# Order of loads and stores in a 7x7 convolution, and of transforms and widenings in a patch filter

## The diff under test

In the 7x7 stage SyncE issues the load of tile t+3 ahead of the wait for tile t and of its store. The wait for `summed` goes, since `measured` comes after it; two semaphores are only counted up. In the last layer the inverse transforms and the widenings alternate in pairs of banks: the transforms in `ps_x` and the widenings in `ps_y` for the most part, `turn` writes `ps_x`, and two of the four widenings of the strip that is begun stand ahead of `output`. ScalarE's copies follow the same order.

```diff
@@ SyncE, 7x7 stage
                 if not first:
                     sp.wait_ge(y_stored[n], ...)
+                    nc.sync.sem_inc(may_load, 1)
...
                 for t in range(NT):
-                    sp.wait_ge(summed, (b * NT + t + 1) * NBL + SLOTS_PS)
-                    sp.wait_ge(measured, b * NT + t + 1)
-                    store(b, t)
                     nt = t + AHEAD
                     if nt < NT:
                         load(b, nt, first and nt < NS)
                     elif not last:
                         load(b + 1, nt - NT)
+                    sp.wait_ge(measured, b * NT + t + 1)
+                    nc.sync.sem_inc(may_store, 1)
+                    store(b, t)
@@ TensorE, last layer
                 if made:
                     pe.wait_ge(wide_scaled, n * 2 + 1)
                     go()
                     invert(ps_x, 0, 0)
-                    invert(ps_y, 0, 1)
-                    pe.wait_ge(grid_ready, n * GRIDS + 1)
-                    go()
-                    invert(ps_x, 0, 2)
+                    project(ps_y, 1, 0)
+                    for ct in range(1, CTS):
+                        pe.wait_ge(grid_ready, n * GRIDS + ct)
+                        go()
+                        invert(ps_x, 0, ct)
+                        pe.wait_ge(wide_ready, n * WIDES + NJ + ct)
+                        go()
+                        project(ps_y, 1, ct)
                 if begun:
                     pe.wait_ge(normed_ready, m + 1)
                     if made:
-                        pe.wait_ge(grid_ready, n * GRIDS + 2)
+                        pe.wait_ge(grid_ready, n * GRIDS + CTS)
                     go()
                     turn()
                 if made:
-                    pe.wait_ge(grid_ready, n * GRIDS + 3)
+                    pe.wait_ge(wide_ready, n * WIDES + NJ + CTS)
                     go()
-                    project(ps_x, 1, 0)
-                    if begun:
-                        pe.wait_ge(turned_ready, m + 1)
-                        go()
-                    project(ps_y, 1, 1)
-                    for j in range(2, NJ):
-                        pe.wait_ge(wide_ready, n * WIDES + NJ + j - 1)
-                        go()
-                        project(ps_y if j % 2 else ps_x, 1, j)
+                    project(ps_y, 1, CTS)
...
                     invert(ps_x, 1, 1)
-                    pe.wait_ge(grid_ready, n * GRIDS + 4)
+                if begun:
+                    if made:
+                        pe.wait_ge(grid_ready, n * GRIDS + CTS + 1)
+                    else:
+                        pe.wait_ge(spectrum_ready, m + 1)
                     go()
-                    invert(ps_y, 1, 2)
+                    project(ps_y, 0, 0)
+                if made:
+                    pe.wait_ge(grid_ready, n * GRIDS + CTS + 2)
+                    go()
+                    invert(ps_x, 1, 2)
+                if begun:
+                    pe.wait_ge(wide_ready, m * WIDES + 1)
+                    go()
+                    project(ps_y, 0, 1)
                 if ended:
...
                     output(ended[2])
                 if begun:
-                    for j in range(NJ):
-                        if j >= 2:
-                            pe.wait_ge(wide_ready, m * WIDES + j - 1)
-                        elif made:
-                            pe.wait_ge(grid_ready, n * GRIDS + 5 + j)
-                        else:
-                            pe.wait_ge(spectrum_ready, m + 1)
+                    if made:
+                        pe.wait_ge(grid_ready, n * GRIDS + GRIDS)
                         go()
-                        project(ps_y if j % 2 else ps_x, 0, j)
+                    project(ps_x, 0, 2)
+                    pe.wait_ge(wide_ready, m * WIDES + 2)
+                    go()
+                    project(ps_y, 0, 3)
```

More of the change, by code:

```diff
@@ L994, in depthwise_mish @@
         normalised = s.sem("normalised")
+        may_load = s.sem("may_load")
+        may_store = s.sem("may_store")
         may_normalise = s.sem("may_normalise")
@@ L1506, in turn @@
                         at = (k * NJ + j) * 2
-                        last = nc.tensor.matmul(ps_y[:, k, j * P:(j + 1) * P],
+                        last = nc.tensor.matmul(ps_x[:, k, j * P:(j + 1) * P],
                                                 normed[:, at:at + 2, :, :].rearrange("p a r c -> p (a r c)"),
@@ L1675, in turn_copy @@
                 nc.scalar.sem_inc(may_start, 1)
-                nc.scalar.activation(turned[:, :, :, :], ps_y[:, :, :].rearrange("p k (j c) -> p k j c", j=NJ), ACT.Copy
+                nc.scalar.activation(turned[:, :, :, :], ps_x[:, :, :].rearrange("p k (j c) -> p k j c", j=NJ), ACT.Copy
                                      ).then_inc(turned_ready, 1)
@@ L1769, in step @@
                 if made:
-                    grid_copy(made, ps_x, 0, 0)
-                    grid_copy(made, ps_y, 0, 1)
-                    grid_copy(made, ps_x, 0, 2)
+                    for ct in range(CTS):
+                        grid_copy(made, ps_x, 0, ct)
+                        wide_copy(made, ps_y, 1, ct)
                 if begun:
@@ L1775, in step @@
                 if made:
-                    for j in range(NJ):
-                        wide_copy(made, ps_y if j % 2 else ps_x, 1, j)
+                    wide_copy(made, ps_y, 1, CTS)
                 if ended:
@@ L1788, in step @@
                     grid_copy(made, ps_x, 1, 1)
-                    grid_copy(made, ps_y, 1, 2)
+                if begun:
+                    wide_copy(begun, ps_y, 0, 0)
+                if made:
+                    grid_copy(made, ps_x, 1, 2)
                     halo_copies(made)
                 if begun:
-                    for j in range(NJ):
-                        wide_copy(begun, ps_y if j % 2 else ps_x, 0, j)
+                    wide_copy(begun, ps_y, 0, 1)
+                    wide_copy(begun, ps_x, 0, 2)
+                    wide_copy(begun, ps_y, 0, 3)
             steps(act, step)
```

## What the kernel has to compute

```python
# layer 2: one 7x7 kernel for all channels, then mish
y = lax.conv_general_dilated(x, w, (1, 1), 'SAME', feature_group_count=c)
return y * jnp.tanh(jax.nn.softplus(y))
...
# layer 3: 64 -> 384 channels, filter per 8x8 patch, 3x3 depthwise, gate, 192 -> 64
x = jnp.einsum('bchw,oc->bohw', x, w_in)
xp = x.reshape(B, C, H // p, p, W // p, p).transpose(0, 1, 2, 4, 3, 5)
xf = jnp.fft.rfft2(xp) * fft_filter
xp = jnp.fft.irfft2(xf, s=(p, p))
x = lax.conv_general_dilated(x, w_dw, padding=[(1, 1), (1, 1)], feature_group_count=C)
x1, x2 = jnp.split(x, 2, axis=1)
x = jax.nn.gelu(x1, approximate=False) * x2
return jnp.einsum('bchw,oc->bohw', x, w_out)
```

## The kernel as it stood

| what | before |
|---|---|
| time, median of 3 runs (lowest to highest) | 17348.62 us (17309.0 to 17350.78) |
| the profiled execution: its time, its span | 17308.98 us, 17307.3 us |
| TensorE busy over the span | 14900.0 us (86%) |
| VectorE busy | 11768.9 us (68%) |
| ScalarE busy | 8795.1 us (51%) |
| chain that ended last | TensorE 49%, ScalarE 7%, issue 7%, VectorE 1% |
| granted TensorE clock, mean | 0.958 |

### Its profile

How to read it: one execution, slowest core, us unless ns; L and a number is a source line. 1 busy time by engine, 2 the same in 40 slices (tenths; PEclk the granted TensorE clock), 3 DMA queues, 4 the chain that set the end, 5 groups by cost and what they waited for, 6 DMA issues and landing times.

```text
span 17307.3 us, 764719 instructions
## 1 busy us (share of the span) xinstructions
PE 14900.0 (86%) x346258; PEld 9109.0 (53%) x346258; DVE 11768.9 (68%) x12554; ACT 8795.1 (51%) x10416; POOL 143.6 (1%) x155
## 2 busy tenths in 40 slices
PE   9888999876777679898889889888898888888988
PEld 9744566422222255555555555555555555555555
DVE  5588455544444457777777777777777777777777
ACT  1111111266666655555555555555555555555554
POOL 0011000000000000000000000000000000000000
PEclk9899999988888899999999999999999999999999
DMA  6599767655545411111111111111111111111111
GB/s 213 183 330 316 167 167 177 144 107 107 112 106 111 100 35 40 40 40 40 40 40 40 39 37 43 38 40 40 40 40 40 40 40 40 40 39 39 42 38 37
DMA packets 1566913, 1457.12 MB, mean 84 GB/s; under 512 B 639076, under 2 KB 1509044, under 8 KB 1553588
## 3 DMA queue, kind: packets, MB, share of 16 engines
q1 hardware_dynamic: 1528628, 1269.99, 30.2%
q0 software_dynamic: 35072, 138.42, 2.3%
HBM read 867.04 MB, written 541.08 MB: 81 GB/s over the span
## 4 chain that ended last, share of the span: by engine, by line
PE 49%; ACT 7%; issue 7%; DVE 1%; ACTq 0%; DMA 0%; SPq 0%; DVEq 0%
PE l_ps_conv L1549 29%; PE l_ps_x L1526 4%; PE l_ps_x L1536 4%; PE l_ps_conv L1560 3%; PE l_ps_y L1526 3%; PE l_ps_y L1536 3%; ACT l_wide L1695 2%; ACT l_grid L1704 2%; PE l_ps_conv L1566 2%; ACT l_spectrum L1685 1%; ACT l_gated L1734 1%; ACT l_turned L1676 1%; PE l_ps_y L1507 1%; PE l_ps_x L1518 0%; DVE l_acc L1832 0%
## 5 line engine op out<-in xcount | busy, mean ns | idle before, releaser
L1832 DVE SCALAR_TENSOR_TENSOR l_acc<-l_grid,l_w_dw,l_acc 128x1024 f32<-128x1024 f32 x4096 | 5230.2, 1282 | 91.7
L1549 PE MATMUL l_ps_conv<-l_grid,l_diag 32*32 32x512 f32 x147456 | 5116.5, 601 | 103.3 <-issue 92.8
L1549 PEld LDWEIGHTS l_ps_conv<-l_grid,l_diag 32*32 32x32 f32 x147456 | 2928.3, 103 | 2107.1 <-issue 1061.3
L1813 DVE TENSOR_TENSOR l_wide<-l_wide,l_gain 128x1536 f32<-128x1536 f32 x1024 | 1754.8, 1755 | 1187.4 <-ACT l_wide L1695 1186.4
L1168 PE MATMUL dw_ps<-dw_padded,dw_band 64*64 64x512 f32 x14336 | 1624.2, 608 | 417.7 <-DVE dw_gate L1226 355.7
L1734 ACT ACTIVATE l_gated<-l_ps_conv 128x512 f32<-128x512 f32 x1024 | 556.1, 595 | 2381.8 <-PE l_ps_conv L1549 2286.8
L851 PE MATMUL dil_ps<-dil_normed,dil_taps 64*32 64x512 f32 (+1 forms) x25200 | 1531.6, 595 | 113.4 <-ACT dil_normed L824 95.1
L1168 PEld LDWEIGHTS dw_ps<-dw_padded,dw_band 64*64 64x64 f32 x14336 | 594.5, 137 | 1411.8 <-issue 1406.3
L851 PEld LDWEIGHTS dil_ps<-dil_normed,dil_taps 64*32 64x32 f32 x25200 | 929.9, 106 | 715.0 <-issue 540.2
L1536 PE MATMUL l_ps_x<-l_to_pixel,l_wide 64*64 64x64 f32 x49152 | 979.7, 222 | 336.9 <-issue 127.3
L1822 DVE TENSOR_TENSOR l_gated<-l_gated,l_ps_conv 128x512 f32<-128x512 f32 x1024 | 656.8, 683 | 867.2 <-ACT l_gated L1734 865.6
(11 more groups left out here) (134 smaller groups left out, 15811.1 us busy)
## 6 DMA issues: line engine op xcount, KB each, us to landing
fwd_x<-in_x SPq DMA_DIRECT2D x128, 1024.0 KB, 7.5
inv_x<-in_x SPq DMA_DIRECT2D x128, 1024.0 KB, 13.8
x<-inv_x POOLq DMA_DIRECT2D x128, 1024.0 KB, 9.2
dw_x<-x SPq DMA_DIRECT2D x512, 256.0 KB, 5.1
l_x_in<-x SPq DMA_DIRECT2D x512, 256.0 KB, 4.9
l_x_res<-x SPq DMA_DIRECT2D x512, 256.0 KB
out_y<-l_x_res SPq DMA_DIRECT2D x512, 256.0 KB, 3.2
x<-dw_x SPq DMA_DIRECT2D x384, 224.0 KB
```

The costliest lines, as they stand in the source:

```text
L1549: last = nc.tensor.matmul(ps_conv[jp, g, :, :], diag[gp, ct, t, :], grid[i][gp, ct, 2 * j + kh:2 * j + kh + 2, kw:kw + W], start=(t == 0), ...
L1813: last = nc.vector.tensor_tensor(wide[k][:, f, :, :], wide[k][:, f, :, :], gain[:, :].unsqueeze(1).broadcast_to([P, NJ, CIN]), ALU.mult)
L1832: nc.vector.scalar_tensor_tensor(acc[h][:, :, :], grid[i][:, PTS, h * HR + kh:h * HR + kh + HR, kw:kw + W], w_dw_s[:, PTS, t:t + 1], acc[h ...
```

## Timing with the edit

Change in run time: -5.2%.

The kernel takes 16439.7 us (16419.83 to 16456.58, 4 runs) against 17343.04 us before (4 runs): ratio 0.948, 95% interval [0.947, 0.950].

A forecast was written before the change was run, and what follows sets the result against it. The 7x7 stage was to be bounded by ScalarE's work with some waits on TensorE, the last layer by TensorE: 17349 - 560 + 40, about 16830 us, between 16650 and 17090.

The forecast's parts named there:

- The chain that the prediction named: 7x7 stage: late loads hold ScalarE 597.7 us, delaying exponentials, VectorE's gates and TensorE's banks; TensorE waits 339.0 and 333.6 us.
- the load coming nearly a tile earlier: 7x7 stage: load needs only the store of tile t-1 landed, 41 us earlier, removing nearly all load waits.
- the size of what would remain: 7x7 stage: ScalarE's 1713 us with some waits on TensorE, and TensorE's work, together about 2050 us.
- The gain forecast for the stage: 7x7 stage: some 560 us gained as its 2610 us fall to about 2050 us.
- wrong sign: Last layer, 256 strips: balance of zero to 0.3 us a strip slower, about 40 us lost in all.
- new waits of about 0.6 us a turn: Last layer: transform 1.16 us, copy 1.19 us, widening between only 0.92 us, leaving a gap of about 0.6 us.
- the waits on the widenings' copies: Last layer: short waits of 0.36 us, predicted mostly to go.
- the gaps marked issue: Last layer: gaps of 1.97 us in one row, part of which the new waits should hide.

## Looking back

### Why the forecast had the direction right and the size wrong

**The main cause is the load in the 7x7 stage.** With that part of the change alone the kernel takes 16567 us instead of 17339 (ratio 0.956), 772 of the 903 us. The chain that the prediction named was the right one: ScalarE waited for late loads ahead of its normalisations, and its exponentials, VectorE's gates and TensorE's accumulators waited behind it. Over the whole stage those waits fell from 675 us (47 times) to 32 us (twice), and TensorE's waits on VectorE from 714 to 60 us.

**What made the load late was mostly the store in front of it.** The prediction put the gain on the load coming nearly a tile earlier, since it no longer waits for tile t. With the load issued after that wait again, but ahead of the store, the kernel still takes only 16625 us, and the stage keeps 77% of its gain. The store's twelve transfers take SyncE 12 us to issue. Before, 47 of the 64 loads were late, by 14 us on average (675 us); with the load ahead of the store but behind the wait there were still 47 such waits, but of 3 us on average (143 us). The shorter head start nearly sufficed; the freedom from the wait was worth the last 174 us of the stage.

**The step that failed: the size of what would remain.** The prediction let the stage fall to 2050 us: ScalarE's 1713 us of work, which leaves some 340 us for its waits on TensorE, a remainder that it took from no row. It fell to about 1860 us. ScalarE stood idle for 141 us of 1850, not 340. The waits on TensorE were not a fixed remainder but in part of the same chain: they came to 228 us before the change and to 122 us after, and nine of the normalisation's, 126 us, were gone. And TensorE, whose work was counted at the old speed, became faster as it became busier: its granted clock rose from 0.85 to 0.99, and the work that had kept it busy for 1871 us took 1756 us. At the old speed that work alone would have been longer than the stage is now. The gain forecast for the stage was too small by about 200 us, half of the 390 us by which the forecast missed.

**The last layer had the wrong sign.** The prediction set new waits of about 0.6 us a turn, each transform waiting for the copy of the one before, against the waits on the widenings' copies that would go and the gaps marked issue (TensorE idle with nothing to wait for) that the new waits would hide, and came to 40 us slower. It was 127 us faster: the full change takes 16440 us, the 7x7 part alone 16567. All the terms were real. The new waits came as expected, 0.6 to 0.7 us each, and the waits on the widenings' copies went (193 us): together, waits on other engines rose from 551 to 804 us over 10570 us of the layer. But the gaps fell from 557 to 212 us, and that outweighs it. The step that failed here is the size given to the gaps. The prediction judged the gaps from one strip and let only "part" of them go; summed over the layer in the trace of before they come to 549 us of 10700, as much as all its waits on other engines (560 us), and they could have been summed then.

The gaps end when TensorE's next block of instructions has come: with the 7x7 part alone, 685 of 696 gaps ended 1.1 to 1.8 us after a transfer of 16384 bytes on the instruction queue had landed. How far the new waits hide them is shown in part. One wait added to the old order, with nothing moved, made the gaps fall by 216 us while it cost 347 us, and the kernel became 224 us slower: a wait alone does not pay for itself. What else the new order does for the gaps stays open. With its second half alone (from `transform` on) the kernel was 61 us faster than with the old order; with its first half alone it was 45 us slower, which is not clear of the spread; both together gained 127. The waits on other engines add up (62 and 193 us more in the halves, 253 in the whole), the gaps do not: they fell by 127 and 148 us in the halves and by 344 us in the whole. Moving every TensorE instruction of the layer by 128 places changed nothing (16556 us), so a mere shift of the stream is not it. That the four longer matmuls of a widening now stand between two transforms of 64 short ones fits, but was not tried by itself.

So the forecast's 560 us gained in the 7x7 stage were 772, and its 40 us lost in the last layer were 127 gained: 212 and 167 us, together the miss of some 390 us but for the spread of the runs.

### What to carry to other kernels

Where one engine issues both, put the loads that are needed next ahead of a store that is needed later: a store takes 12 us to issue here, and standing behind it was 11 of the 14 us by which 47 of 64 loads came late. When a wait is taken out of a chain that runs through several engines, count the idle time of the whole chain, and the slow clock that came with it, as gain, and look for the next limit in the busiest engine's work at the full clock. Gaps without a releaser are a term like any other: sum them over the stage before setting them against new waits.

### What was not expected of the hardware

TensorE ran at a mean granted clock of 0.85 in the stage while it was busy for 1871 of 2610 us, and at 0.99 when the stage kept it busy for 1756 of 1850 us. With the load ahead of the store but behind the wait for the tile (16625 us) it was 0.95. Of the 3584 shorter convolution matmuls, those of a tile's tail block, 1221 took over 1.5 times the median before, the longest 687 ns at a median of 376; after, none did, the longest 378 ns. The slow ones took nearly twice as long, which fits the lower of the two clock levels, 1.2 against 2.4 GHz.

Many of the gaps marked issue lie inside runs of matmuls with no semaphore between them. In one strip of the kernel with the 7x7 part alone (start us, us, engine, instruction, count, idle before):

```profile
11999.87 3.41 PE L1553 MATMUL l_ps_conv<-l_grid,l_diag 32*32 32x512 f32 x97
12004.06 4.45 PE L1553 MATMUL l_ps_conv<-l_grid,l_diag 32*32 32x512 f32 x128 [0.78 <-issue]
12008.90 2.33 PE L1553 MATMUL l_ps_conv<-l_grid,l_diag 32*32 32x512 f32 x63 [0.39 <-issue]
```

Between two gaps lie 128 matmuls, each with its weight load: 256 instructions. The Trainium skill, "Runtime: NRT & Kernel Launch", section "Instruction fetch mechanics", says that an engine's instructions are refilled in blocks of 16 KiB, 256 instructions; the spacing in this row agrees. It also calls the cost of crossing a block "mostly hidden"; here the gaps come to 557 us of 10570 in the old order, and the measurement decides. The record of transfers shows that the gaps end with such a refill. Over the whole execution (queue, transfers, MB, share of the DMA engines' time):

```profile
q8 instruction: 2733, 44.78, 1.1%
```

All 2733 are of 16384 bytes. Of the 696 gaps from 5750 to 16320 us in this kernel, 685 ended 1.1 to 1.8 us after one of them had landed, at a median of 1.40 us; the waits on other engines ended at any distance from one (0.15 to 5.4 us, leaving out 5% at either end). In 99 of 100 cases one of these transfers started at least 3.3 us after the one before, while two transforms in a row, 128 matmuls with 128 weight loads, take 2 x 1.16 us. That transforms back to back run ahead of the supply, and that a widening or a wait between them lets it catch up, follows from these numbers but was not tried with the supply changed.
